# Local attention: outputs weighed with channels in rows, and probabilities divided by their sums before they are turned

## The diff under test

The weighing swaps its operands: values are the weights (64 keys by 64 channels), turned probabilities are streamed (64 keys by 32 tokens), and the output has 64 channels in rows and 32 tokens in columns. It goes to the rows of half g % 2 and to the columns of tile g // 2, so the eight groups fill the same two banks as before. The units O0 and O1, their transposes and `outs` are gone; ScalarE copies the banks of E0 and E1 straight into `outs_t`. Since the output can no longer be scaled by a value per row, VectorE multiplies the probabilities by the inverse sums (`even`), ahead of their transposes. ScalarE's order takes E0 and E1 around QT0, and both squares of the queries after them; VectorE does the sums, the inversion and `even` between the ropes of Q0 and Q1. The rows of the output weights are laid out on the host to match.

```diff
@@ units and orders @@
-        FLOW = [[M0, M1, V0, V1, Q0, Q1, E0, E1, QT0, QT1, K0, K1, KT0, KT1, O0, O1, PT0, PT1, W],
+        FLOW = [[M0, M1, V0, V1, Q0, Q1, E0, E1, QT0, QT1, K0, K1, KT0, KT1, PT0, PT1, W],
...
-        ACT_ORDER = [[V0, V1, QT0, Q0, QT1, Q1, KT0, KT1, O0, O1, PT0, K0, PT1, K1],
+        ACT_ORDER = [[V0, V1, E0, QT0, E1, QT1, Q0, Q1, KT0, KT1, PT0, K0, PT1, K1],
...
-        EXP_AT, BIAS_AT = [V1, QT0], PT0
+        EXP_AT, BIAS_AT = [V1, E0], PT0
@@ tensor @@
-            def turn_outs(u, n, bank):
-                half = (O0, O1).index(u)
-                pe.wait_ge(out_left, 2 * n + 2)
-                turn_pairs(outs[:, half * HALF:(half + 1) * HALF, :, :], bank)
-
             def project(g, q, bank):
-                pe.wait_ge(act_took, count("act", g, q, O1))
+                pe.wait_ge(act_took, count("act", g, q, E1))
...
             def turn_probs(u, n, bank):
                 half = (PT0, PT1).index(u)
-                pe.wait_ge(exped, 2 * n + 2)
+                pe.wait_ge(evened, 2 * n + 2)
                 turn_pairs(probs[:, half * HALF:(half + 1) * HALF, :, :], bank)
...
                 for g in range(GROUPS):
                     for w in range(4):
                         for h in range(2):
-                            mm = pe.matmul(weighed_bank(h)[windows[w], g * DH:(g + 1) * DH], probs_t[rows[h], g, windows[w]],
-                                           values[rows[h], p, w, g, :], start=True, stop=True)
+                            mm = pe.matmul(weighed_bank(h)[rows[g % 2], (g // 2) * P + WIN * w:(g // 2) * P + WIN * w + WIN],
+                                           values[rows[h], p, w, g, :], probs_t[rows[h], g, windows[w]], start=True, stop=True)
@@ scalar @@
-                elif u in (O0, O1):
-                    r = (O0, O1).index(u)
+                elif u in (E0, E1):
+                    r = (E0, E1).index(u)
                     dst, src, func = outs_t[:, 4 * r:4 * r + 4, :], as_tiles, ACT.Copy
@@ vector @@
-            def take_outs(n, weighed_parity):
+            def even(n):
+
                 dve.wait_ge(inverted, n + 1)
                 for h in range(2):
-                    dve.wait_ge(weighed, 2 * n + h + 1)
-                    dve.tensor_tensor(outs[:, :, h, :], by_head(weighed_bank(h)),
-                                      inverse[:, weighed_parity, h, :].unsqueeze(2).to_broadcast([P, 8, DH]), ALU.mult).then_inc(out_left, 1)
+                    here = probs[:, :, h, :]
+                    dve.tensor_tensor(here, here, inverse[:, h, :].unsqueeze(2).to_broadcast([P, 8, DH]), ALU.mult).then_inc(evened, 1)
...
                     for h in range(2):
                         shift(h, n)
+                    if q == 2 and last:
+                        scale_tables(0, l + 1, q_loaded)
+                    rope(Q0, n + 2, 4 * in_batch(u) + q + 2, bank[Q0], at(Q0))
                     for h in range(2):
                         total(h, n)
-                    invert(n, q % 2)
-                    if q == 2 and last:
-                        scale_tables(0, l + 1, q_loaded)
-                    for v in (Q0, Q1):
-                        rope(v, n + 2, 4 * in_batch(u) + q + 2, bank[v], at(v))
-                    take_outs(n, 1 - q % 2)
+                    invert(n)
+                    even(n)
+                    rope(Q1, n + 2, 4 * in_batch(u) + q + 2, bank[Q1], at(Q1))
```

More of the change, by code:

```diff
@@ L1408, in local_stack @@
         values = sb("values", [P, 4, 4, GROUPS, DH])
-        neg_max, sums, inverse = sb("neg_max", [P, 2, GROUPS]), sb("sums", [P, 2, GROUPS]), sb("inverse", [P, 2, 2, GROUPS])
+        neg_max, sums, inverse = sb("neg_max", [P, 2, GROUPS]), sb("sums", [P, 2, GROUPS]), sb("inverse", [P, 2, GROUPS])
         probs, probs_t = sb("probs", [P, GROUPS, 2, DH]), sb("probs_t", [P, GROUPS, P])
-        outs, outs_t = sb("outs", [P, GROUPS, 2, DH]), sb("outs_t", [P, 8, P])
+        outs_t = sb("outs_t", [P, 8, P])
         x_chunk, xn, sq, xc = sb("x_chunk", [P, CH]), sb("xn", [P, CH]), sb("sq", [P, CH]), sb("xc", [P, CH])
@@ L1418, in local_stack @@
          chunk_staged, unit, act_took, dve_took, reduced, clamped, cos_sin_added, rnorm_made, qk_normed, scored, maxed, shifted,
-         exped, summed, inverted, weighed, out_left, rstd_ready, normed, primed, x_out) = (
+         exped, summed, inverted, evened, weighed, rstd_ready, normed, primed, x_out) = (
             sem(n) for n in ("loaded", "set_up", "x_copied", "q_loaded", "k_loaded", "v_loaded", "out_loaded", "ffn_loaded",
@@ L1422, in local_stack @@
                              "reduced", "clamped", "cos_sin_added", "rnorm_made", "qk_normed", "scored", "maxed", "shifted",
-                             "exped", "summed", "inverted", "weighed", "out_left", "rstd_ready", "normed", "primed", "x_out"))
+                             "exped", "summed", "inverted", "evened", "weighed", "rstd_ready", "normed", "primed", "x_out"))
         tile_staged = [sem("tile_staged_even"), sem("tile_staged_odd")]
@@ L1428, in local_stack @@
         MADE_CREDIT = 2
-        V0, V1, Q0, Q1, O0, O1, QT0, QT1, K0, K1, KT0, KT1, PT0, PT1, W = range(15)
-        CENTER, VAR, SPREAD, G0, U0, G1, U1, G2, U2, DOWN = range(15, 25)
-        M0, M1, E0, E1 = range(25, 29)
+        V0, V1, Q0, Q1, QT0, QT1, K0, K1, KT0, KT1, PT0, PT1, W = range(13)
+        CENTER, VAR, SPREAD, G0, U0, G1, U1, G2, U2, DOWN = range(13, 23)
+        M0, M1, E0, E1 = range(23, 27)
         GATES, UPS = [G0, G1, G2], [U0, U1, U2]
@@ L1438, in local_stack @@
         HEADS = [M0, M1, E0, E1]
-        FLOW = [[M0, M1, V0, V1, Q0, Q1, E0, E1, QT0, QT1, K0, K1, KT0, KT1, O0, O1, PT0, PT1, W],
-                [M0, M1, V0, V1, Q0, Q1, E0, E1, QT0, QT1, K0, K1, KT0, KT1, O0, O1, PT0, PT1, CENTER, W, VAR],
-                [M0, M1, V0, V1, Q0, Q1, E0, E1, QT0, QT1, K0, K1, KT0, KT1, SPREAD, O0, O1, PT0, PT1, W, G0, U0, G1, U1, G2, U2],
-                [M0, M1, V0, V1, Q0, Q1, E0, E1, QT0, QT1, K0, K1, KT0, KT1, DOWN, O0, O1, PT0, PT1, W]]
+        FLOW = [[M0, M1, V0, V1, Q0, Q1, E0, E1, QT0, QT1, K0, K1, KT0, KT1, PT0, PT1, W],
+                [M0, M1, V0, V1, Q0, Q1, E0, E1, QT0, QT1, K0, K1, KT0, KT1, PT0, PT1, CENTER, W, VAR],
+                [M0, M1, V0, V1, Q0, Q1, E0, E1, QT0, QT1, K0, K1, KT0, KT1, SPREAD, PT0, PT1, W, G0, U0, G1, U1, G2, U2],
+                [M0, M1, V0, V1, Q0, Q1, E0, E1, QT0, QT1, K0, K1, KT0, KT1, DOWN, PT0, PT1, W]]
@@ L1443, in local_stack @@
         ORDER = [[v for v in flow if v not in HEADS] for flow in FLOW]
-        BANK = {M0: 0, M1: 1, V0: 2, V1: 3, Q0: 4, Q1: 5, E0: 6, E1: 7, QT0: 2, QT1: 3, K0: 0, K1: 1, KT0: 2, KT1: 3, O0: 4, O1: 5,
+        BANK = {M0: 0, M1: 1, V0: 2, V1: 3, Q0: 4, Q1: 5, E0: 6, E1: 7, QT0: 2, QT1: 3, K0: 0, K1: 1, KT0: 2, KT1: 3,
                 PT0: 6, PT1: 7, W: 2}
         BANKS = [BANK, {**BANK, CENTER: 4, VAR: 3},
-                 {**BANK, SPREAD: 4, O0: 5, O1: 2, W: 3, G0: 4, U0: 5, G1: 2, U1: 6, G2: 7, U2: 3},
-                 {**BANK, DOWN: 4, O0: 5, O1: 2, W: 3}]
@@ L1449, in local_stack @@
-        ACT_ORDER = [[V0, V1, QT0, Q0, QT1, Q1, KT0, KT1, O0, O1, PT0, K0, PT1, K1],
-                     [V0, V1, QT0, Q0, QT1, Q1, KT0, KT1, O0, O1, PT0, K0, PT1, CENTER, K1],
-                     [V0, V1, QT0, Q0, QT1, Q1, KT0, KT1, O0, O1, PT0, K0, PT1, K1, G0, G1, G2],
-                     [V0, V1, QT0, Q0, QT1, Q1, KT0, KT1, O0, O1, PT0, K0, PT1, K1]]
-        EXP_AT, BIAS_AT = [V1, QT0], PT0
+                 {**BANK, SPREAD: 4, W: 3, G0: 4, U0: 5, G1: 2, U1: 6, G2: 7, U2: 3},
+                 {**BANK, DOWN: 4, W: 3}]
@@ L1454, in local_stack @@
+        ACT_ORDER = [[V0, V1, E0, QT0, E1, QT1, Q0, Q1, KT0, KT1, PT0, K0, PT1, K1],
+                     [V0, V1, E0, QT0, E1, QT1, Q0, Q1, KT0, KT1, PT0, K0, PT1, CENTER, K1],
+                     [V0, V1, E0, QT0, E1, QT1, Q0, Q1, KT0, KT1, PT0, K0, PT1, K1, G0, G1, G2],
+                     [V0, V1, E0, QT0, E1, QT1, Q0, Q1, KT0, KT1, PT0, K0, PT1, K1]]
+        EXP_AT, BIAS_AT = [V1, E0], PT0
         DVE_ORDER = [[Q0, Q1, K0, K1, W],
@@ L1461, in local_stack @@
         RING = 4
-        LAST = [O0, O1, W, CENTER, VAR, SPREAD, G0, U0, G1, U1, G2, U2, DOWN]
-        LAST_BANK = {E0: 6, E1: 7, O0: 4, O1: 5, W: 2, CENTER: 3, VAR: 0, SPREAD: 1, G0: 2, U0: 3, G1: 4, U1: 5, G2: 6, U2: 7, DOWN: 0}
+        LAST = [E0, E1, W, CENTER, VAR, SPREAD, G0, U0, G1, U1, G2, U2, DOWN]
+        LAST_BANK = {E0: 6, E1: 7, W: 2, CENTER: 3, VAR: 0, SPREAD: 1, G0: 2, U0: 3, G1: 4, U1: 5, G2: 6, U2: 7, DOWN: 0}
         TAKERS = {"unit": ORDER, "act": ACT_ORDER, "dve": DVE_ORDER}
@@ L1473, in count @@
             if isinstance(g, str):
-                return start + N_GROUPS * PER_GROUP[kind] + [v for v in LAST if kind == "unit" or taken_by(v) == kind].index(u) + 1
+                return start + N_GROUPS * PER_GROUP[kind] + [v for v in LAST if (v not in HEADS if kind == "unit" else taken_by(v) == kind)].index(u) + 1
```

(29 more changed lines are left out.)

## What the kernel has to compute

```python
def local_attention(q, k, v):
    b, h, n, d = q.shape
    w = WINDOW                                   # 32
    nw = n // w
    bq = q.reshape(b, h, nw, w, d)
    ...
    bk2, bv2 = (look(bk), look(bv))              # a window and the one before it: 64 keys
    ...
    sim = jnp.einsum('bhwie,bhwje->bhwij', bq, bk2) * QK_SCALE
    sim = jnp.where(mask, -jnp.finfo(sim.dtype).max, sim)
    attn = jax.nn.softmax(sim, -1)
    out = jnp.einsum('bhwij,bhwje->bhwie', attn, bv2)
    return out.reshape(b, h, n, d)
...
    out = out.transpose(0, 2, 1, 3).reshape(b, n, INNER)
    return out @ Wo                              # INNER = 1024, Wo 1024 x 128
```

## Where the time went without the edit

| | |
|---|---|
| measured, median of 3 | 7078.9 us |
| profiled execution, its own time | 7070.15 us |
| profiled execution, span | 7068.4 us |
| TensorE matmuls (PE) busy | 6643.9 us (94%) |
| TensorE weight loads (PEld) busy | 3787.2 us (54%) |
| VectorE (DVE) busy | 4894.7 us (69%) |
| ScalarE (ACT) busy | 3504.0 us (50%) |
| GpSimd (POOL) busy | 3197.1 us (45%) |

### Its profile

One profiled execution on the slowest core, in us unless ns is written; L12 is line 12 of the kernel. 1 busy time (PEld: TensorE's weight loads), 2 busy tenths in 40 slices (PEclk: granted clock), 3 DMA queues, 4 the chain that ended last, 5 costly groups with the idle time before them and its releaser, 6 DMA issues. The chain is left out here.

```text
span 7068.4 us, 207422 instructions
## 1 busy us (share of the span) xinstructions
PE 6643.9 (94%) x80134; PEld 3787.2 (54%) x80134; DVE 4894.7 (69%) x10360; ACT 3504.0 (50%) x6403; POOL 3197.1 (45%) x1555
## 2 busy tenths in 40 slices
PE   7998999989989989999979999999999999999998
PEld 3444444444444444444346666666666666666665
DVE  5676666666643335555478888888888888888886
ACT  3454445445533323444445555555555555555554
POOL 1101100110110001111168878888888887887885
PEclk9999999999989988999989999999999999999999
DMA  0000000000000000000022222222222222222222
GB/s 35 4 1 1 4 1 1 4 1 1 1 25 0 0 9 1 1 1 1 1 62 47 49 66 52 46 69 50 49 63 55 47 63 56 48 47 72 47 48 59
DMA packets 334642, 209.90 MB, mean 30 GB/s; under 512 B 240520, under 2 KB 268848, under 8 KB 333248
## 3 DMA queue, kind: packets, MB, share of 16 engines
q1 hardware_dynamic: 333632, 196.17, 11.5%
HBM read 39.70 MB, written 2.10 MB: 6 GB/s over the span
## 5 line engine op out<-in xcount | busy, mean ns | idle before, releaser
L1624 POOL TENSOR_TENSOR D_roped<-D_by_cos,D_by_sin 128x1024 f32<-128x1024 f32 x388 | 917.0, 2364 | 561.4 <-DVE D_by_sin L1944 511.5
L1626 POOL TENSOR_TENSOR D_rnorm<-D_norm_c,const_minus_half 128x16 f32<-128x16 f32 x388 | 1129.5, 2911 | 28.9 <-DVE D_norm_c L1955 17.3
L488 DVE TENSOR_REDUCE A_att_part_max<-A_psum 128x1 f32<-128x512 f32 x1024 | 660.9, 686 | 191.1 <-PE A_psum L372 190.7
L1630 POOL TENSOR_TENSOR D_roped<-D_roped,D_rnorm 128x1024 f32<-128x1024 f32 x388 | 738.0, 1902 | 55.7
L478 POOL TENSOR_TENSOR A_att_inverse_wide<-A_att_inverse,A_att_one 128x512 f32<-128x512 f32 x64 | 66.5, 1039 | 1528.4 <-DVE A_att_inverse L499 1528.4
L381 PEld LDWEIGHTS A_psum<-const_ident,A_att_probs 128*128 128x128 f32 x4096 | 442.0, 142 | 429.1 <-issue 258.4
L1949 DVE TENSOR_REDUCE D_norm<-D_square 128x8 f32<-128x512 f32 x776 | 510.9, 678 | 169.8 <-ACT D_square L1879 161.6
L446 ACT ACTIVATE A_att_probs<-A_psum,A_att_neg_max 128x1024 f32<-128x1024 f32 x512 | 565.6, 1109 | 93.2 <-DVE A_att_neg_max L493 93.2
L381 PE MATMUL A_psum<-const_ident,A_att_probs 128*128 128x128 f32 x4096 | 569.8, 281 | 34.7 <-DVE A_att_probs_t L432 21.0
L449 ACT ACTIVATE A_att_probs_t<-A_psum 128x512 f32<-128x512 f32 x512 | 304.7, 595 | 578.8 <-PE A_psum L381 578.8
L372 PE MATMUL A_psum<-A_k_all,A_q_all 64*128 64x512 f32 x2048 | 526.1, 633 | 46.6 <-ACT A_att_probs L446 41.1
(11 more groups left out here) (260 smaller groups left out, 13265.0 us busy)
## 6 DMA issues: line engine op xcount, KB each, us to landing
D_values<-D_values SPq DMA_DIRECT2D x1544, 64.0 KB
D_k_t<-D_k_t SPq DMA_DIRECT2D x386, 64.0 KB
D_x_chunk<-D_xb SPq DMA_DIRECT2D x98, 128.0 KB, 2.7
D_x_tile<-D_xa SPq DMA_DIRECT2D x390, 32.0 KB, 1.9
D_table<-local_rotary SPq DMA_DIRECT2D x14, 640.0 KB, 6.8
B_w<-gated_w SPq DMA_DIRECT2D x2, 2048.0 KB, 10.4
D_q_w<-local_qkv SPq DMA_DIRECT2D x7, 512.0 KB, 3.5
D_k_w<-local_qkv SPq DMA_DIRECT2D x7, 512.0 KB, 5.6
```

Of the source, the lines that this page charges most:

```text
L488: dve.tensor_reduce(self.part_max[:, h, c:c + 1], self.scores[h][:, c * CH:(c + 1) * CH], AX.X, ALU.max).then_inc(self.part_maxed, 1)
L1624: pool.tensor_tensor(roped[:, which, :], by_cos[:, which, :], by_sin[:, which, :], ALU.add).then_inc(cos_sin_added, 1)
L1626: pool.tensor_tensor(rnorm[:, which, :], norm2_c[:, which, :], consts["minus_half"][:, 0:H], ALU.pow).then_inc(rnorm_made, 1)
L1630: pool.tensor_tensor(heads, heads, rnorm[:, which, :].unsqueeze(2).to_broadcast([P, H, DH]), ALU.mult).then_inc(qk_normed, 1)
```

## Timing with the edit

The kernel now needs 1.1% more time.

The changed kernel takes 7155.4 us (median of 4 runs, 7140.4 to 7176.5) against 7078.3 us for the kernel before in the same comparison: 77 us more, ratio 1.0114 with a 95% interval of 1.01 to 1.0127. The kernel before was measured again beside each group of experiments (7085.0 and 7084.4 us, against 7078.3 here), the changed kernel was not. Two runs of the kernel before in the last comparison, of 7830 and 11308 us at mean granted clocks of 0.82 and 0.66, are left out.

The account below looks back on a forecast made before the run. The prediction took TensorE to bound the local-attention loop; 1.28 us for the weighing plus 0.1 for the multiply minus 0.97 spared made +0.4 us a tile, +79 us over 192 tiles, so 7158 us, range 6930 to 7260.

Parts of the forecast that it names:

- The bound: Local-attention loop, 192 tiles: TensorE, busy 2044.05 of 2100.00 us, bounds; time given or spared there goes nearly whole into the end.
- What is removed: Eight transposes of the outputs in each tile go, sparing TensorE 0.87 us.
- The weighing: Its 128 load and matmul pairs, now with 64-column loads, go from 1.62 to 2.9 us a tile, 1.28 more.
- What only changes place: Multiply by inverse sums, two output copies and turning of probabilities only move; the multiply is priced at 0.1 us a tile.
- The sum: Per tile of the local-attention loop: 1.28 + 0.1 - 0.97 = +0.4 us, times 192 = +79 us.
- the 0.1 us of the projection's wait: In each tile the projection no longer waits for the second copy of turned outputs, estimated to spare 0.1 us.
- The rival: Loads hide behind each other as today, weighing stays 1.62 us, kernel takes about 6900 to 6930 us; chance of faster 0.38.

## Looking back

### Why the forecast time held though two of its terms did not

- **Main cause.** The chain of ScalarE and VectorE inside a tile became longer than TensorE's work and holds TensorE up. TensorE is idle 0.94 us of each tile of 18.09 us, where it was 0.47 us of 17.65; its busy time per tile did not change (17.15 against 17.18 us). With the multiply of the probabilities cut to one column (the division is left out) and one square moved ahead of the output copies, the kernel took 7071.1 us against 7155.4 for the changed one and 7084.4 for the kernel before in the same comparison. Shortening the chain at these two points takes the whole loss away, with the wide weighing still in place. How much each lengthening of the chain costs by itself is not shown.
- **The bound.** The forecast took TensorE as the bound both before and after the change. Before it was: the wide weighing alone, put into the old kernel, cost 136 us. After it is not: taking the wide weighing out of the changed kernel gave back 6 us of the 159 that 0.83 us a tile would make. This is the step that failed.
- **What is removed.** 0.87 us of transposes a tile, forecast and gone from the timeline. In the first tile of a chunk the projection follows the turned probabilities after 0.87 us (6000.75 to 6001.62) instead of 1.01 (6020.49 to 6021.50), close to the 0.1 us that was estimated.
- **The weighing.** Forecast at 2.9 us, between 2.8 for loads that overlap partly and 3.5 for two loads side by side; measured 2.45 us. The direction and its reason (wider loads) held, the term was mis-sized by 0.45 us a tile, 86 us over 192 tiles. A load lasts 134 ns at 64 columns against 105 at 32, but a pair rose only from 12.7 to 19.1 ns, not to 27: loads overlap more than was assumed.
- **What only changes place.** The multiply, the copies of the outputs and the turning of the probabilities were forecast at 0.1 us a tile, "on engines with slack"; TensorE's idle time grew by 0.47 us a tile. Slack as a share of the stretch (VectorE was busy 83% of it) says nothing of a chain within a tile. Three things lengthened it. The copies of the outputs stand ahead of the squares of the queries and wait for a longer weighing: in the first tile of a chunk VectorE waited 0.46 us for the squares. The first rope stands ahead of the sums, where VectorE waits 0.32 us for the queries. And the multiply, with both inputs in SBUF, takes 807 ns on average where the one out of PSUM took 680: in the second tile its two halves took 2.16 us against 1.28 before, beside an operation of GpSimd.
- **The sum.** The weighing was priced 0.45 us too dear and the waits 0.37 us too cheap, and the 0.1 us of the projection's wait is part of the idle time that was measured. With the measured terms it is 0.83 + 0.47 - 0.87 = 0.43 us a tile, 83 us. That the forecast of 7158 us lies 3 us from the measured 7155.4 is luck: two errors, each of 71 us or more over 192 tiles, nearly cancel.
- **The rival.** The other side, a gain, asked for loads that hide as well as before and a weighing of 1.62 us. Even with the old weighing, which takes that long, put back (the outputs are then not laid out for the projection) the changed kernel takes 7149.1 us, so the rival's time of about 6900 to 6930 us was out of reach for a reason that neither side had priced.

### What to carry to other kernels

Before pricing a change in the bound engine's work, follow the chain that the same edit lengthens on the other engines, within one iteration: from the instruction that starts it to the one that frees the bank or buffer which the bound engine needs next. Where two paths of almost equal length meet at one instruction, shortening either alone shows nothing (here 28 us and none), and shortening both shows the cause (84 us). An elementwise operation moved from PSUM to SBUF operands should be placed where GpSimd is not working on SBUF: with the multiply put behind both ropes, where GpSimd starts its addition, the changed kernel took 7325.0 us, 170 more.

### What the runs showed of the hardware

**A multiply with two SBUF inputs waits for GpSimd.** Out of PSUM the multiply took 677 to 692 ns in all 386 cases of the kernel before. With both inputs in SBUF it took 676 to 1998 ns in the changed kernel, and with the multiply put behind both query ropes up to 2869 ns. In that last kernel, one that begins while GpSimd adds two tensors lasts until just after the addition's end at 5998.76:

```profile
5996.30 2.46 POOL L1625 TENSOR_TENSOR D_roped<-D_by_cos,D_by_sin 128x1024 f32<-128x1024 f32 x1 [2.58 <-PE D_psum L1666]
5996.46 2.85 DVE L1975 TENSOR_TENSOR D_probs<-D_probs,D_inverse 128x512 f32<-128x512 f32 x1
```

The multiply ends at 5999.31, 0.55 us after the addition, about one undisturbed duration. The Trainium skill states this ("SBUF — State Buffer", Who interferes with whom): an instruction of VectorE with two SBUF inputs contends with a GpSimd instruction that reads SBUF, and the contention is an exclusive lock. This trace agrees.

**TensorE's clock fell after a wait of 1.93 us.** In the changed kernel with the old weighing, TensorE waited 1.93 us ahead of L1722 (up to 6027.13) and 0.24 us a little earlier. From about 6029.2 to 6032.6 its granted clock was 0.50, the 1.2 GHz level, and the units in that stretch ran at that pace:

```profile
6027.13 1.05 PE L1722 MATMUL D_psum<-const_inv_d,D_sq 128*128 128x1 f32 x8 [1.93 <-ACT D_xc L1870]
6028.05 0.59 PE L1687 MATMUL D_psum<-D_mask,D_ident 128*128 128x512 bf16 x2
6028.57 1.81 PE L1694 MATMUL D_psum<-D_k_t,D_q_t 64*32 64x64 f32 x128
6030.31 3.07 PE L1655 MATMUL D_psum<-D_v_w,D_x_tile 128*64 128x512 f32 x8
```

```profile
6030.00:6031.00 1.00, 1.00 (x28) 0.43 (x15) 0.60 (x1) 0.00 (x0) 1.00 (x1) 0.50 0.07 16
6031.00:6032.00 1.00, 1.00 (x4) 0.24 (x2) 0.97 (x3) 0.00 (x0) 1.00 (x2) 0.50 0.00 0
```

The values unit lasts 3.07 us there against 1.94 at full clock. A wait of 2.02 us one tile earlier, ahead of the masks (up to 6010.14), was not followed by a fall, so what decides it stays open. So time won for TensorE and then spent waiting was partly lost a second time: that kernel's mean clock over 3000 us is 0.97 against 0.99. The four runs of the changed kernel itself show the same tie: 7140.4 and 7147.4 us at a mean clock of 0.971, 7163.5 at 0.967, 7176.5 at 0.965.
